# The causal mask of one attention layer moves from TensorE into VectorE's pass over the scores

**Profiler page.** One profiled execution on the slowest core, in us unless ns is written; L12 is line 12 of the kernel. 1 busy time (PEld: TensorE's weight loads), 2 busy tenths in 40 slices (PEclk: granted clock), 3 DMA queues, 4 the chain that ended last, 5 costly groups with the idle time before them and its releaser, 6 DMA issues. The chain is left out here.

```text
span 2248.3 us, 40661 instructions
## 1 busy us (share of the span) xinstructions
PE 2083.6 (93%) x15918; PEld 919.8 (41%) x15918; DVE 1581.1 (70%) x1988; ACT 1365.1 (61%) x2715; POOL 204.6 (9%) x382
## 2 busy tenths in 40 slices
PE   6999999999999699999889999999998989999998
PEld 2222222222234222222346566656665534444453
DVE  6999999999944899999445555555555265555553
ACT  4899999999974399999644444454445232222253
POOL 3011101110112311111000000000000010000000
PEclk7999999999989699999999999999999999999999
DMA  3010101010010101010100111011101124545420
GB/s 94 2 27 14 31 21 30 15 31 21 20 26 0 44 21 25 25 33 8 27 5 12 22 14 23 11 24 14 21 10 20 26 69 114 129 112 127 115 64 19
DMA packets 106861, 82.42 MB, mean 37 GB/s; under 512 B 54832, under 2 KB 89520, under 8 KB 102720
## 3 DMA queue, kind: packets, MB, share of 16 engines
q1 hardware_dynamic: 106016, 79.55, 15.5%
q0 software_dynamic: 480, 0.26, 0.1%
q10 hardware_dynamic: 192, 0.20, 0.0%
HBM read 62.98 MB, written 2.42 MB: 29 GB/s over the span
## 5 line engine op out<-in xcount | busy, mean ns | idle before, releaser
L1025 DVE TENSOR_REDUCE a0nm<-ps 128x2 f32<-128x1024 f32 x512 | 586.4, 1214 | 13.2 <-PE ps L892 11.1
L1003 ACT ACTIVATE a0p<-ps 128x512 f32<-128x512 f32 x1024 | 544.6, 599 | 74.9 <-PE ps L912 58.7
L926 PE MATMUL ps<-a0p,a0vst 128*32 128x256 f32 x4096 | 333.7, 397 | 26.9 <-ACT a0p L1003 13.9
L1025 DVE TENSOR_REDUCE a1nm<-ps 128x2 f32<-128x1024 f32 x256 | 294.5, 1215 | 10.4 <-PE ps L892 9.5
L1003 ACT ACTIVATE a1p<-ps 128x512 f32<-128x512 f32 x512 | 275.6, 596 | 40.5 <-PE ps L912 31.6
L912 PE MATMUL ps<-a0qm,a0k 32*128 32x512 bf16 x1024 | 278.1, 390 | 0.0
L1851 DVE TENSOR_REDUCE canm<-ps 128x1 f32<-128x128 f32 (+7 forms) x256 | 182.1, 753 | 115.3 <-PE ps L1714 114.5
L1802 ACT ACTIVATE cap_long<-ps,canm 128x1024 f32<-128x1024 f32 (+3 forms) x128 | 121.5, 952 | 190.1 <-DVE canm L1851 190.1
L2083 ACT ACTIVATE ex_s<-ps 128x512 f32<-128x512 f32 x128 | 76.4, 597 | 253.0 <-PE ps L2038 253.0
L892 PE MATMUL ps<-a0k,a0q 32*128 32x512 bf16 x1024 | 203.0, 395 | 23.4 <-DVE a0nm L1025 19.9
L926 PE MATMUL ps<-a1p,a1vst 128*32 128x256 f32 x2048 | 164.1, 392 | 6.4 <-ACT a1p L1003 5.5
(11 more groups left out here) (316 smaller groups left out, 2497.2 us busy)
## 6 DMA issues: line engine op xcount, KB each, us to landing
ex_wb<-ex_w_dram SPq DMA_DIRECT2D x62, 512.0 KB, 6.1
carrow<-car_dram SPq DMA_DIRECT2D x32, 256.0 KB, 4.3
xc_res<-a0rec SPq DMA_DIRECT2D x15, 256.0 KB
a0q<-a0parts_sb SPq DMA_DIRECT2D x96, 32.0 KB, 2.0
a0k<-a0parts_sb SPq DMA_DIRECT2D x96, 32.0 KB, 2.0
a1q<-a1parts_sb SPq DMA_DIRECT2D x96, 32.0 KB
a1k<-a1parts_sb SPq DMA_DIRECT2D x84, 32.0 KB
f2wg<-in_ex_gate SPq DMA_DIRECT2D x32, 64.0 KB, 1.8
```

Of the source, the lines that this page charges most:

```text
L926: last = pe.matmul(R.ps[32 * j:32 * j + 32, 6, cols], vst[:, g, s, j * HG // 4, :], p[:, s % 2, j, cols], start=(g == 0 and s == 0 and hal ...
L1003: act.activation(p[:, s % 2, e, :], R.ps[:, score_bank(n), :], ACT.Exp).then_inc(exp_done, 1)
L1025: dve.tensor_reduce(nm[:, u % 2, tb, 2 - 2 * z:4 - 2 * z, hf], R.ps[:, bank:bank + 2, :], X_AXIS, ALU.max, negate=True).then_inc(bank_free, 1)
```

**Starting point.**

| what | value |
|---|---|
| time of the kernel, median of 3 | 2253.03 us |
| time of the profiled execution | 2250.09 us |
| its span | 2248.3 us |
| busy over the span: PE, DVE, ACT | 93%, 70%, 61% |
| causal layer, first to last score product (L1714) | 1147.7 to 1752.1 us |
| 1200 to 1700 us: PE, DVE, ACT busy | 92.1 to 93.9, 54.8 to 57.3, 46.6 to 49.8 us of each 100 |
| granted TensorE clock there | 1.00 |
| load of 64 KB (`f2wg`), issue to landing | 1.8 us |

**Reference program.**

```python
att = jnp.einsum('bqhd,bkhd->bhqk', q, k) * scale
causal = jnp.tril(jnp.ones((Tx, Tx), dtype=bool))
att = jnp.where(causal, att, -jnp.inf)
att = jax.nn.softmax(att, axis=-1)
y = jnp.einsum('bhqk,bkhd->bqhd', att, v)
```

**Change tried.** VectorE's pass adds the mask to the scores, writes the negated sum to `p` in SBUF and takes the minimum of the row with it (the negated maximum). ScalarE's exponential reads that row of `p` in place, with scale -1. The mask products are gone, and the score products wait for `max_done` where they waited for `exp_done`. The mask is a 1024-wide f32 row in the unused tile `xc`: zeros, written by GpSimd, and the 128x128 triangle, loaded by a DMA at the start of the causal layer, for which VectorE waits; the earlier load of a bf16 tile is gone.

```diff
+LARGEST = float(np.finfo(np.float32).max)
...
-    w, late = W.qkv, W.late
+    w, late = W.qkv, R.xc[:].rearrange("p c t -> p (c t)")[:, 0:T]
...
+        sp.dma_start(late[:, T - 128:T], dram["late"]).then_inc(W.late_loaded, 16)
         load_weights(2)
...
             if scores_of(n, long):
-                pe.wait_ge(exp_done, scores_of(n, long))
+                pe.wait_ge(max_done, scores_of(n, long))
             full = (tb + 1) * 128
             end = tb // 4
-            width = full - end * CW
-            for hh in range(2):
-                pe.matmul(R.ps[:, 2 * hh + end, width - 128:width], R.identb[:], late[:], start=True, stop=False,
-                          skip_group_check=True)
...
                     last = pe.matmul(R.ps[:, 2 * hh + c, 0:cols], q[rows, hp % 2, b, tb * 128:(tb + 1) * 128],
-                                     k[rows, hp % 2, b, c * CW:c * CW + cols], start=c != end, stop=True,
-                                     skip_group_check=True)
+                                     k[rows, hp % 2, b, c * CW:c * CW + cols], start=True, stop=True)
...
-        pe.wait_ge(W.late_loaded, 16)
...
-                src = R.ps[:, 2 * hh:2 * hh + 2, :].rearrange("p a c -> p (a c)")[:, 0:(tb + 1) * 128]
-                act.activation(p[long][:, hh, 0:(tb + 1) * 128], src, ACT.Exp, bias=nm[:, a % 4:a % 4 + 1],
-                               accum_out=rs[:, b, tb, hh:hh + 1]).then_inc(exp_done, 1)
+                row = p[long][:, hh, 0:(tb + 1) * 128]
+                act.activation(row, row, ACT.Exp, bias=nm[:, a % 4:a % 4 + 1], scale=-1.0, accum_out=rs[:, b, tb, hh:hh + 1]).then_inc(exp_done, 1)
...
-                dve.tensor_reduce(nm[:, a % 4:a % 4 + 1], src, X_AXIS, ALU.max, negate=True).then_inc(max_done, 1)
+                dve.tensor_tensor_reduce(p[long][:, hh, 0:(tb + 1) * 128], src, late[:, T - (tb + 1) * 128:T], -1.0, LARGEST,
+                                         ALU.add, ALU.min, nm[:, a % 4:a % 4 + 1]).then_inc(max_done, 1)
...
+        dve.wait_ge(W.late_loaded, 17)
...
+        pool.memset(late[:, 0:T - 128], 0.0).then_inc(W.late_loaded, 1)
...
-        def load_late(pool):
-            pool.dma_start(W2.late[:], dram["late"]).then_inc(W2.late_loaded, 16)
```

More of the change, by code:

```diff
@@ L2387, in build_program @@
     W2.down, W2.wo = W2.add("down", [C, C], dram["L2_kv_down"]), W2.add("wo", [128, HEADS // 2, C], dram["L2_wout"])
-    W2.late, W2.late_loaded = tile(held, "late", [128, 128], BF16), nc.alloc_semaphore("late_loaded")
+    W2.late_loaded = nc.alloc_semaphore("late_loaded")
     W2.qkv = W2.tile("qkv", [C, 2, 3, C])
@@ L2484, in first_half @@
             stages += [norm.stage(), mix_stage(nc, R, ctx, WM, norm, after_mix)]
-        def load_late(pool):
-            pool.dma_start(W2.late[:], dram["late"]).then_inc(W2.late_loaded, 16)
-        norm = after_mix.norm = Norm(R, 2, 0, W2, after_mix.ready, pool_program=load_late)
+        norm = after_mix.norm = Norm(R, 2, 0, W2, after_mix.ready)
         stages += [norm.stage(), latent_stage(nc, R, W2, lat)]
```

**Estimate beforehand.** The prediction took TensorE to bound the causal layer, and summed -30 (mask products) - 4 (freed banks) + 6 (VectorE's pass) + 2 (start) = -26 us, to 2227 us, range 2211 to 2246 us.

**Effect.** The edit hardly moved the run time (-0.44%).

| kernel | median | range | runs |
|---|---|---|---|
| before | 2251.11 us | 2246.24 to 2253.18 | 7 |
| changed | 2240.65 us | 2236.99 to 2242.96 | 7 |

The ratio is 0.9956, with a 95% interval of 0.9943 to 0.997: 10.5 us less, where 26 were forecast. The profiled execution took 2241.38 us, span 2239.6.

What follows compares the result with a forecast made beforehand.

Steps and rivals of the forecast that it cites:

- The price of the mask products: Ahead of each of 128 score groups on TensorE: removal saves at most 0.31 us each, 40 us, of which 30 us counts.
- The share on the path: Causal layer's chain of waits: about 74% of the 128 groups have their mask products on the path, making 30 us.
- The banks freed early: Score products no longer wait for the exponential, a wait that cost 5.2 us; 4 us of it was taken as gain.
- VectorE's pass: Combined pass streams like the maximum, plus 0.1 us for two results; near 58 passes on the chain, 6 us lost.
- The way to a slower kernel: VectorE's combined pass costs an addition and a maximum in turn, 2.4 us for 1024 elements, giving 2273 us.
- ScalarE's source: ScalarE's switch of source for the exponential was taken as neutral, within 2 us.
- The start: At the start of the causal layer, VectorE's wait for the 64 KB mask adds about 2 us.

**Why the prediction was wrong.**

The direction was right and the size was not: 26 us less were forecast, 10.5 came (2240.65 us against 2251.11), a time that still lies inside the stated range. The main cause is that the mask products were priced far too high. With them left out of the old kernel and nothing else changed, the time fell by 17.3 us, where the forecast had 30 for them. The layer repeats one pattern 16 times, a batch of 8 tiles, and the length of one repetition, the period, fell from 38.55 to 37.62 us, which is 14.8 us over the layer. The rest of the gap is smaller: banks freed early brought about 1 us and not 4, and the new work of VectorE and ScalarE cost 5.7 to 6.4 us together, as a sum near the forecast.

**The price of the mask products: the step that failed.** The forecast took 0.31 us a tile, from the start of the mask's weight load to the start of the scores' load, 40 us for 128 tiles. It then took 74% of that as lying on the path, 30 us. But that interval is not what goes when the mask goes. Of the 0.31 us, 0.03 lay beside the end of the transposes' loads, and 0.17 came back in the changed kernel as a pause in front of the scores, whose weights fill 64 rows of the array (half height). Only 0.11 us went. From the transposes' load to the scores it was 0.70 us with two mask products, 0.64 with one bf16 product put back into the changed kernel, and 0.59 with none. So a product of 128 columns costs 0.055 us here, and the pair 0.11. Two such products put back into the changed kernel took 10.5 us (2251.12 us), and one took 5.8 (2246.42 us). That the two took just the whole gain is a coincidence: that kernel still has the new passes and the banks freed early, whose effects nearly cancel there. Only at the two tiles of a batch where TensorE came to the mask after a wait for the exponential was more saved, 0.21 to 0.24 us each. Six times 0.11 and twice 0.21 are 1.08 us a batch, 17 us in all; the measured period gives 0.93, as one tile waits away 0.15 to 0.21 us at ScalarE's copy in the two batches looked at.

The Trainium skill, page "TensorE: Matmul & The Clock Gate", section "Step-by-step: what each phase is for", gives 55.6 ns from one product of 128 columns to the next at the full clock, and says that the drain of one overlaps the filling of the next. The trace agrees, at a granted clock of 1.00: 0.05 to 0.06 us for each product. The Trainium skill, page "TensorEngine Tiling (Array Packing)", section "Key Properties", says that "changing tiling mode (not just tile) drains the TensorE". No run here shows that by itself, and none speaks against it. Between full-height products and the 64-row scores the loads stood still for 0.17 us behind f32 transposes, 0.16 us behind one bf16 product and 0.10 us behind two. But a pause of 0.17 us also stands between two projections of the changed kernel that are both full height:

```profile
1406.25 0.19 PEld L1690 LDWEIGHTS ps<-sq_res,a2qkv 128*128 128x128 f32 x1 [0.31 <-ACT capT_long L1789]
1406.61 0.19 PEld L1690 LDWEIGHTS ps<-sq_res,a2qkv 128*128 128x128 f32 x1 [0.17 <-issue]
```

What makes the pause ahead of the scores stays open; what it did to the gain is measured.

**The share on the path.** The mask products held 3.1% of the chain of waits in a stretch of 160 us, 5.0 us, which is 19 us over the layer's 605 us. The forecast took from the chain only a share of the tiles, 74%, and multiplied it by the 0.31 us of the rows. The chain's own 19 us are nearer to the 15 to 17 us measured, but partly by coincidence: they are 0.20 us at about three quarters of the tiles, where 0.11 us went at six tiles of eight and 0.21 to 0.24 at two.

**The banks freed early, forecast 4 us.** With the scores made to wait for the exponentials again, the changed kernel took 2241.54 us, and its period was 0.05 us longer: 0.9 us. The 5.2 us of that wait stood in front of the mask products. With the mask gone the wait runs beside the 0.17 us pause ahead of the scores: at the first of the two tiles of a batch where the wait stood, transposes to scores is 0.82 us with the wait (1397.73 to 1398.55) and 0.78 without (1401.74 to 1402.52). With products in front of the scores the wait does cost: the old kernel with both new passes has a period of 38.90 us, and the changed kernel with two products put back, which differs from it in this wait, in what the products multiply and in what VectorE's pass adds, 38.66, or 3.8 us over the layer. The gains of the two parts overlap, and the forecast added them up.

**VectorE's pass, forecast 6 us lost.** The rate was right: 1222 and 689 ns for 1024 and 512 elements, the maximum 1220 and 686. The extra was too high. The read of the accumulator is 83 ns, but its row starts before the pass's row ends (0.08 us at 1381.88, the pass from 1380.73 to 1381.95), and the exponential started 1.27 us after the pass began, 1.26 before the change. With this pass alone the old kernel took 2252.19 us against 2250.98, 1.2 us more. The way to a slower kernel that was named, a pass that costs an addition and a maximum one after the other (2.4 us for 1024 elements), did not come.

**ScalarE's source, taken as neutral.** Reading SBUF instead of the banks made each exponential about 30 ns longer at every length from 128 to 1024 (31 ns at 128, 34 at 1024), while the read of its accumulator got 8 to 9 ns shorter (194 to 186 ns behind the long rows, 196 to 187 behind the short). On top of VectorE's pass it cost 5.2 us (2257.43 against 2252.19), 4.5 by the period. ScalarE is busy only 50 of 100 us there, but its exponentials and copies end TensorE's waits at several places of a batch: the chain gave the long and short exponentials 6.9% and 6.0% in the changed kernel, from 4.7% and 2.6%. VectorE's term and this one missed by about 5 us each in opposite directions, so it is luck that the new work as a whole came near the forecast. The Trainium skill, page "VectorE: DVE Perf Modes", section "The TRN2 errata — SBUF-src ops pay a fixed extra latency per instruction", gives ScalarE a fixed part of 224 cycles from SBUF and 172 from PSUM at 1.2 GHz, an estimate of 43 ns more. The trace has the same sign and a smaller size, about 30 ns (1148 against 1114 ns at 1024 elements, 394 against 363 at 128), and the measurement decides.

**The start, forecast 2 us lost.** VectorE now waits for the mask before its first copy. From the layer's first projection to its first scores it was 12.84 us before (1134.82 to 1147.66) and is 13.76 now (1135.78 to 1149.54): 0.9 us.

**The sum.** Each of four steps has a kernel of its own, and their medians lead from the old kernel to the changed one: VectorE's pass +1.2 us (2250.98 to 2252.19), ScalarE's source +5.2 (to 2257.43), the mask moved from TensorE's products into that pass, with the later start, -15.9 (to 2241.54), and the banks freed early -0.9 (to 2240.65), in all -10.3 us. The change as a whole gave -10.5, with an interval of -12.8 to -6.8. No large term is missing.

**What to carry to other kernels.**

Price a TensorE instruction that is to go by how much its neighbours move together, not by its row or by the distance to the next row: find a place in the same trace where the same neighbours stand without it, or take the slope from one to two of them. When two parts of a change shorten the same wait, count it once. Moving a pass to another source can lengthen each instruction of an engine that looks half idle, here by about 30 ns; count how often that engine ends a wait of the bottleneck, and multiply, as an estimate.

**What was unexpected of the hardware.**

A bf16 product of 128 columns, whose row reads 0.22 us, cost 0.055 us between the transposes and the scores. Ahead of the half-height scores TensorE's loads stood still for 0.17 us behind f32 transposes, 0.16 behind one bf16 product and 0.10 behind two; the cause of the pause is open. The combined add-and-minimum pass with a full f32 result runs as fast as the maximum alone (1222 against 1220 ns for 1024 elements), and the read of its accumulator (83 ns) lies under it. ScalarE's exponential in place in SBUF took about 30 ns more than from the banks (394 against 363 ns for 128 elements, 1148 against 1114 for 1024).
